# Linear attention: input in four lots, one semaphore per weight, loading stage merged, clips on VectorE, bias sum first on GpSimd

### What does this kernel compute?

```python
def linear_attention_ref(u, Wq, Wk, Wv, Wb, bb, Wo, bo, scale):      # u = layernorm(x); 16 heads of 8
    q, k, v = (u @ Wq.T), (u @ Wk.T), (u @ Wv.T)                     # each split in heads
    beta = clip(sigmoid(u @ Wb.T + bb), 0.8, 0.999)
    phi_q, phi_k = elu(rope(q)) + 1, elu(rope(k)) + 1
    # running states over the 2048 positions, per head and per value feature:
    #   S[t] = beta[t] * S[t-1] + phi_k[t] * v[t];   Z[t] = beta[t] * Z[t-1] + phi_k[t]
    # y[t] = (phi_q[t] . S[t]) / (phi_q[t] . Z[t] + 1e-6)
    # h = y @ Wo.T + bo + u;  result = h / rms(h) * scale
x = x + linear_attention_ref(layernorm(x), ...)
```

### Which lines change?

The loading stage is gone. Its transfers and those of the weights are issued by SyncE in one list during the first layer norm, X in four lots of four tiles, the tables `cos` and `sin` in two parts each, all with semaphores of their own; SyncE doesn't wait for them at the end of that stage. The first use of each waits for it. VectorE clips the decays, after the rotation of the first chunk, and GpSimd adds the bias to U as its first work in linear attention. The copy of the identity to bfloat16 moves behind the rotation of the first chunk.

```diff
--- before.py
+++ after.py
@@ -65,7 +65,7 @@
-def layernorm(nc, G, name, loads, inner, gain=None, shift=None, ahead=None):
+def layernorm(nc, G, name, loads, inner, gain=None, shift=None, ahead=None, arrived=None):
@@ -100,6 +100,8 @@
                 def statistics(i):
+                    if arrived and i % TC == 0:
+                        dve.wait_ge(arrived[0][i // TC], 16)
                     nc.vector.bn_stats(stats[:, i, :], X[:, i, :]).then_inc(S("stats"), 1)
@@ -181,6 +183,8 @@
             def _(pool):
+                if arrived:
+                    pool.wait_ge(arrived[2], 1)
                 for g in range(GROUPS):
@@ -202,6 +206,8 @@
             def _(pe):
+                if arrived:
+                    pe.wait_ge(arrived[1], 16)
                 for i in range(NT):
@@ -226,11 +232,30 @@
         bo, scale = S.sb("bo", [P, P]), S.sb("scale", [P, P])
-        layernorm(nc, G, "ln1", [
-            (wqk[:, :, :], W["la_wqk"]), (wb[:, :], W["la_wb"]), (bb[:, :], W["la_bb"]),
-            (cos[:, :], W["la_cos"]), (sin[:, :], W["la_sin"]), (wv[:, :, :], W["la_wv"]),
-            (pick[:, :, :], W["la_pick"]), (wo[:, :], W["la_wo"]),
-            (bo[:, :], W["la_bo"].to_broadcast([P, P])), (scale[:, :], W["la_scale"].to_broadcast([P, P]))], False)
+        x_view = W["x"].rearrange("(i p) f -> p i f", p=P)
+        nc.gpsimd.memset(mhalf[:, :], -0.5).then_inc(S("half"), 1)
+        def in_order_of_use(sp):
+            for c in range(NC):
+                sp.dma_start(X[:, bass.ts(c, TC), :], x_view[:, bass.ts(c, TC), :]).then_inc(S(f"x{c}"), 16)
+                if c == 0:
+                    sp.dma_start(G["ident"][:, :], W["ident"]).then_inc(S("ident"), 16)
+            sp.dma_start(wqk[:, :, :], W["la_wqk"]).then_inc(S("wqk"), 16)
+            sp.dma_start(cos[:, 0:CH], W["la_cos"][:, 0:CH]).then_inc(S("table0"), 16)
+            sp.dma_start(sin[:, 0:CH], W["la_sin"][:, 0:CH]).then_inc(S("table0"), 16)
+            sp.dma_start(wb[:, :], W["la_wb"]).then_inc(S("wb"), 16)
+            sp.dma_start(bb[:, :], W["la_bb"]).then_inc(S("wb"), 16)
+            sp.dma_start(wv[:, :, :], W["la_wv"]).then_inc(S("wv"), 16)
+            sp.dma_start(bo[:, :], W["la_bo"].to_broadcast([P, P])).then_inc(S("bo"), 16)
+            sp.dma_start(pick[:, :, :], W["la_pick"]).then_inc(S("pick"), 16)
+            sp.dma_start(cos[:, CH:T], W["la_cos"][:, CH:T]).then_inc(S("table1"), 16)
+            sp.dma_start(sin[:, CH:T], W["la_sin"][:, CH:T]).then_inc(S("table1"), 16)
+            sp.dma_start(wo[:, :], W["la_wo"]).then_inc(S("wo"), 16)
+            sp.dma_start(scale[:, :], W["la_scale"].to_broadcast([P, P])).then_inc(S("scale"), 16)
+            sp.dma_start(G["ffn_gain"][:, :], W["ffn_gain"]).then_inc(S("ffn"), 16)
+            sp.dma_start(G["ffn_shift"][:, :], W["ffn_shift"]).then_inc(S("ffn"), 16)
+        layernorm(nc, G, "ln1", [], False, ahead=in_order_of_use, arrived=([S(f"x{c}") for c in range(NC)], S("ident"), S("half")))
         ring = [S.ps(f"acc{k}", [P, CH]) for k in range(8)]
@@ -249,6 +274,10 @@
         with nc.Block() as block:
+            @block.sync
+            def _(sp):
+                sp.wait_ge(S("ffn"), 2 * 16)
             @block.tensor
@@ -281,15 +310,22 @@
+                pe.wait_ge(S("wqk"), 16)
                 queries_keys(0)
+                pe.wait_ge(S("wb"), 2 * 16)
                 for c in range(NC):
                     nc.tensor.matmul(beta_ps[c][:, :], wb[:, :], UT[:, bass.ts(c, CH)], start=True, stop=True).then_inc(S("zb"), 1)
+                pe.wait_ge(S("wv"), 16)
                 for c in range(NC):
...
                         queries_keys(c + 1)
+                    if c == 0:
+                        pe.wait_ge(S("pick"), 16)
                     if c:
+                        if c == 1:
+                            pe.wait_ge(S("wo"), 16)
                         outputs(c - 1)
@@ -324,6 +360,7 @@
+                act.wait_ge(S("wb"), 2 * 16)
                 for c in range(NC):
@@ -342,6 +379,8 @@
                 def rotate(c, n):
+                    if c < 2 and n == 0:
+                        dve.wait_ge(S(f"table{c}"), 2 * 16)
                     dve.wait_ge(S("qk"), 4 * c + n + 1)
@@ -422,6 +461,12 @@
                 rotated(0)
+                dve.wait_ge(S("ident"), 16)
+                nc.vector.tensor_copy(G["identb"][:, :], G["ident"][:, :]).then_inc(S("identb"), 1)
+                for c in range(NC):
+                    dve.wait_ge(S("sigmoid"), c + 1)
+                    b = beta[:, bass.ts(c, CH)]
+                    nc.vector.tensor_scalar(b, b, 0.8, 0.999, ALU.max, ALU.min).then_inc(S("clip"), 1)
                 features(0)
@@ -470,17 +515,14 @@
-                for c in range(NC):
-                    pool.wait_ge(S("sigmoid"), c + 1)
-                    b = beta[:, bass.ts(c, CH)]
-                    pool.tensor_scalar(b, b, 0.8, 0.999, ALU.max, ALU.min).then_inc(S("clip"), 1)
+                pool.wait_ge(S("bo"), 16)
+                pool.tensor_tensor(ub[:, :, :], U[:, :, :], bo[:, :].unsqueeze(1).to_broadcast([P, NT, P]), ALU.add).then_inc(S("ub"), 1)
+                pool.wait_ge(S("scale"), 16)
                 for c in range(NC):
...
                             to_stream(c - 2)
-                        if c == 0 and e == 0:
-                            pool.tensor_tensor(ub[:, :, :], U[:, :, :], bo[:, :].unsqueeze(1).to_broadcast([P, NT, P]), ALU.add).then_inc(S("ub"), 1)
                     if c:
@@ -2316,26 +2358,7 @@
         stored = nc.alloc_semaphore("stored")
-        x_view = W["x"].rearrange("(i p) f -> p i f", p=P)
         out_view = out.rearrange("(i p) f -> p i f", p=P)
-        with Stage(nc, "start") as S:
-            with nc.Block() as block:
-                @block.sync
-                def _(sp):
-                    sp.dma_start(G["X"][:, :, :], x_view).then_inc(S("here"), 16)
-                    sp.dma_start(G["ident"][:, :], W["ident"]).then_inc(S("ident"), 16)
-                    sp.dma_start(G["ffn_gain"][:, :], W["ffn_gain"]).then_inc(S("here"), 16)
-                    sp.dma_start(G["ffn_shift"][:, :], W["ffn_shift"]).then_inc(S("here"), 16)
-                    sp.wait_ge(S("here"), 48)
-                @block.gpsimd
-                def _(pool):
-                    pool.memset(G["mhalf"][:, :], -0.5).then_inc(S("half"), 1)
-                @block.vector
-                def _(dve):
-                    dve.wait_ge(S("ident"), 16)
-                    nc.vector.tensor_copy(G["identb"][:, :], G["ident"][:, :]).then_inc(S("identb"), 1)
         linear_attention(nc, G, W)
...
```

### Where does the old version spend its time?

How to read it: one execution, slowest core, us unless ns; L and a number is a source line. 1 busy time by engine, 2 the same in 40 slices (tenths; PEclk the granted TensorE clock), 3 DMA queues, 4 the chain that set the end, 5 groups by cost and what they waited for, 6 DMA issues and landing times. The chain is left out here.

```text
span 1512.8 us, 30851 instructions; the slowest of 8 cores (1502.7 to 1512.8 us)
## 1 busy us (share of the span) xinstructions
PE 1230.2 (81%) x12590; PEld 700.5 (46%) x12590; DVE 998.0 (66%) x1745; ACT 621.5 (41%) x1216; POOL 416.7 (28%) x416
## 2 busy tenths in 40 slices
PE   3787385999996872889999999966895898999984
PEld 1232154998884541333333333325574443555543
DVE  3899637767755363689988886516753864777733
ACT  1111234000002260567888888842772003445433
POOL 1755505312102042332221111220001560344440
PEclk9898687999985875899999999976997999999996
DMA  4000100000000425200000000003001000000001
GB/s 129 0 0 0 30 0 16 4 3 3 4 2 25 55 42 83 45 3 2 2 3 2 2 2 2 2 2 116 1 1 32 26 27 0 1 2 2 1 1 43
DMA packets 20397, 27.11 MB, mean 18 GB/s; under 512 B 6880, under 2 KB 15904, under 8 KB 19744
## 3 DMA queue, kind: packets, MB, share of 16 engines
q1 hardware_dynamic: 17056, 23.34, 6.6%
q0 software_dynamic: 3200, 1.79, 0.7%
HBM read 16.38 MB, written 0.13 MB: 11 GB/s over the span
## 5 line engine op out<-in xcount | busy, mean ns | idle before, releaser
L1400 DVE TENSOR_REDUCE caq_most<-caq_s 128x2 f32<-128x1024 f32 (+3 forms) x320 | 320.5, 1060 | 72.2 <-PE caq_s L1216 41.5
L1310 ACT ACTIVATE caq_pt<-caq_s 128x512 f32<-128x512 f32 (+3 forms) x640 | 299.7, 535 | 81.5 <-PE caq_s L1249 55.4
L1264 PE MATMUL caq_pv<-caq_pt,ca_vh 128*9 128x256 f32 (+2 forms) x2176 | 171.2, 387 | 0.6 <-ACT caq_pt L1310 0.5
L1241 PE MATMUL caq_s<-ca_qs,ca_ks 64*128 64x512 bf16 (+3 forms) x640 | 138.7, 355 | 18.3 <-ACT caq_pt L1310 8.8
L1216 PE MATMUL caq_s<-ca_ks,ca_qs 64*128 64x512 bf16 (+3 forms) x640 | 121.1, 366 | 29.6 <-PEq L40 22.5
L2248 POOL TENSOR_TENSOR ahead_room<-ahead_room 128x512 f32<-128x512 f32 x56 | 77.6, 1385 | 141.5 <-ACT ahead_room L2227 141.5
L2256 DVE TENSOR_REDUCE bas_most<-bas_s 128x2 f32<-128x1024 f32 x64 | 77.8, 1223 | 39.1 <-PE bas_s L2111 39.1
L2227 ACT ACTIVATE ahead_room<-bas_s 128x1024 f32<-128x1024 f32 x64 | 65.6, 1025 | 89.0 <-PE bas_s L2129 89.0
L1216 PEld LDWEIGHTS caq_s<-ca_ks,ca_qs 64*128 64x128 bf16 x640 | 32.1, 95 | 125.5 <-DVE caq_most L1400 66.2
L1378 POOL TENSOR_TENSOR caq_rden<-caq_sums,caq_minus 128x16 f32<-128x16 f32 x16 | 46.8, 2926 | 152.3 <-ACT caq_sums L1331 152.3
L1241 PEld LDWEIGHTS caq_s<-ca_qs,ca_ks 64*128 64x128 bf16 x640 | 48.3, 94 | 78.3 <-ACT caq_pt L1310 59.2
(11 more groups left out here) (412 smaller groups left out, 2514.8 us busy)
## 6 DMA issues: line engine op xcount, KB each, us to landing
ca_qs<-ca_parts SPq DMA_DIRECT2D x48, 64.0 KB
bak_w<-in_ba_w SPq DMA_DIRECT2D x8, 320.0 KB, 2.9
ca_ks<-ca_parts POOLq DMA_DIRECT2D x24, 64.0 KB, 5.9
ca_ks<-ca_parts SPq DMA_DIRECT2D x24, 64.0 KB
m_up<-in_moe_up SPq DMA_DIRECT2D x2, 640.0 KB, 5.8
m_down<-in_moe_down SPq DMA_DIRECT2D x2, 640.0 KB
la_cos<-in_la_cos SPq DMA_DIRECT2D x1, 1024.0 KB, 9.0
la_sin<-in_la_sin SPq DMA_DIRECT2D x1, 1024.0 KB, 11.2
```

What stands on the lines that cost most here:

```text
L1241: mm = nc.tensor.matmul(s2[job % RING][:, lo:CH], ks[half(h), 2 * q + a, k * P:(k + 1) * P], qs[half(h), 2 * q + a, c * CH + lo:(c + 1) * ...
L1264: mm = nc.tensor.matmul(pv[h * VW:h * VW + USED, lo:hi], vh[:, k, HEADS * q + h, :], pt[n % SLOTS][:, h, lo:hi], start=k == 0 and lo == 0, ...
L1310: nc.scalar.activation(pt[n % SLOTS][:, 2 * a + h, lo:CH], s2[job % RING][:, lo:CH], ACT.Exp, scale=scale).then_inc(S("emptied"), 1)
L1400: nc.vector.tensor_reduce(most[b % 2][:, 2 * a:2 * a + 2, i, k:k + 1], s1[u % UNITS][:, :, 0:T_.width(u)], AX.X, ALU.max).then_inc(S("max" ...
```

### What were the times without the change?

| what | us |
|---|---|
| time before, median of 3 | 1517.58 (1517.44 to 1523.75) |
| the profiled execution | 1514.66 |
| its span, slowest core | 1512.8 (cores 1502.7 to 1512.8) |
| VectorE busy, whole span | 998.0 |
| TensorE busy, whole span | 1230.2 |
| first statistics of the layer norm start | 10.13 |
| last copy of the layer norm ends | 20.80 |
| first matmul of linear attention starts | 29.68 |

### What was expected?

It took the loading stage and the wait for all weights to bound the start, VectorE linear attention from about 50 us; 12.5 + 1.5 + 3.4 = 17.4 us off 1517.6 gave 1500, forecast 1500.5, range 1495 to 1507 (8 in 10).

### Faster or slower?

New time over old: 0.9878, so faster.

The changed kernel takes 1501.63 us (median of 6 runs, 1496.48 to 1520.67) against 1518.92 us before; the ratio is 0.9878, 95% interval 0.9853 to 0.9903. Repeated on two other chips, beside the kernel before, it gave 0.9891 (0.9839 to 0.9943) and 0.9885 (0.9860 to 0.9910). In some executions of either kernel the cores of one die, or of both, run at a visibly lower clock and take longer; the medians above hold them, every ratio and every mean over several executions leaves them out.

The account below looks back on a forecast made before the run.

Parts of the forecast that it names:

- Start of linear attention: First matmul of linear attention near 17.1 us instead of 29.68, by earlier statistics and no wait for weights: 12.5 us gained.
- First matmuls at the higher clock: Linear attention's first matmuls, 0.86 us each at the lower clock, may be quick sooner after little idle time: 1.5 us.
- The bias sum beside the scan: In linear attention, GpSimd's bias sum moved ahead of VectorE's scans gives back 3.4 us: a scan took 4.88 instead of 1.44.
- The clips bind nothing: Clips, 8.82 us on GpSimd, end beside the first scan; on VectorE they fit into 5.5 us of waiting for the exponential.
- Later stages only shift: Stages behind linear attention only move earlier, as nothing waits on absolute time; no gain of their own in the sum.
- The strongest way to no gain: TensorE's mean granted clock falling from 0.896 to 0.885 over 1230 busy us would cost about 15 us, leaving 1515 us.

Follow-up runs that it names:

- loading half: The changed kernel with clips and bias sum back in their old places on GpSimd; 1498.1 us, ratio 0.9921 to the kernel before.
- compute half: The kernel before with clips on VectorE after `rotated(0)` and the bias sum as GpSimd's first work; 1502.5 us, ratio 0.9941.
- the repetition: The changed kernel run again unchanged, beside the kernel before as control on the same chip; 1493.4 us against 1510.3, ratio 0.9885.

### Why was the prediction right?

The forecast was 1500.5 us, and 1501.63 was measured; the range of 1495 to 1507 held it. The main cause is the one named: linear attention no longer waits for its weights, and its loads are issued earlier. The median core starts it at 18.6 us instead of 27.2, and with the loading half of the change alone the kernel took 1498.1 us, 0.9921 of the kernel before on the same chip. But each term of the sum was off. Up to the next layer norm the change is worth 12.4 us (the terms below make 11.6 of them) where the sum had 17.4; that the total is near is luck, because 4.9 us that nobody forecast came behind the first block.

- **Start of linear attention: 12.5 us forecast, 8.6 measured.** This step failed in its size, in two ways. It took 29.68 us for the start before, from the slowest core; the eight cores lie between 25.3 and 29.7, with a median of 27.2, and no later stage makes the cores wait for each other (in that one execution their spans run from 1502.7 to 1512.8 us). And it let the first `ve`, the variance of the layer norm's first tiles, come at 8.9 us, with all of X there by 8 to 9 us in any order of issue. The median is 10.5, because VectorE now waits for the lots of X (1.64 and 1.27 us on the slowest core), the third of which landed at 8.8 us, where all of X had landed by 8.0 before. Of the 8.6 us, 3.1 come from issuing earlier and merging the stages, and 5.4 from not waiting: with all weights awaited the first matmul started at 24.1 us. Later traces of the two kernels gave 8.2 and 7.2 us for the same 8.6.
- **First matmuls at the higher clock: 1.5 us forecast, about 0.6 came.** The eight matmuls of the first chunk take 5.8 us before and 5.2 after in the median (5.2 to 6.6 and 3.7 to 6.7 between the cores). TensorE had been idle for 1.4 us ahead of them instead of 7.1. Six of the eight cores still start them at the lower clock level, 0.85 us apart; the other two have all eight at the higher level, in 3.67 us. Over all traces 5 of 32 cores did so after 1.4 us of idle time, and none of 56 after 5.5 us or more. The Trainium skill, in "TensorE: Matmul & The Clock Gate", Part 1: The HAM clock gate, says that the number of slow matmuls at the start varies from run to run of one kernel; the eight cores here agree, with 4 to 7 slow ones before and 0 to 7 after.
- **A loss that wasn't seen: 0.5 us.** ScalarE now waits for a weight ahead of its first sigmoid, and its table load (1.28 us) sits behind that wait and behind the wait for the matmul; before it ran during the matmuls. From the first matmul of beta to the first sigmoid it is 2.4 us instead of 1.1, of which a quicker row of sigmoids (2.42 us for four instead of 3.26) gives back 0.8. It is 2.4 us with the loading half alone and 1.1 with the compute half alone; that it is this one wait, and not another part of the loading half, was not tested.
- **The bias sum beside the scan: 3.4 us forecast, 2.9 measured.** The mechanism is shown: with only the clips and the bias sum moved, the stretch from the first features to the second chunk's first rotation falls from 11.6 to 8.8 us; with only the loads changed it stays at 11.7. The scan now takes 1.93 us rather than the 1.44 that was assumed. The Trainium skill, in "SBUF — State Buffer", section "SBUF: two separate sides", says that a VectorE operation with two SBUF inputs and a GpSimd operation that reads SBUF exclude each other for a whole instruction. The trace agrees: the scan issued at 49.85 us ended at 54.73, 1.1 us behind the bias sum (53.66), while the product before it, one of whose inputs is in PSUM, took its usual 0.66 us beside the same sum:

```profile
49.27 0.66 DVE L371 TENSOR_TENSOR la_kv<-la_acc,la_phi 128x512 f32<-128x512 f32 x1
```

- **The clips bind nothing.** Right: the first scan follows the features by 2.5 us in every kernel.
- **"Later stages only shift": they gained 5 to 6 us.** This step failed in its mechanism. At the next layer norm the median core was 12.4 us ahead (10.7 in the repetition), in time 17.3 (16.9). The rest lies behind the first block, in code that did not change. No bias of the comparison shows: the kernel before against itself gave 1.0002. It isn't the early start as such: with an idle pause of 8.2 us put back, the kernel kept some 4 us of it, though its next layer norm started at 169.8 us, near that of before. And it isn't tied to one half of the change: the loads alone have 4 us of it, the clips and the bias sum alone 6. Whether it is TensorE's clock is open. On two later chips the mean granted clock is 0.896 in the kernel before; on one of them it is 0.900 in each half of the change and in the kernel with the pause, on the other 0.900 in the changed kernel. But on the first chip it is 0.895 in both, and from the next layer norm to the end the traced execution of the changed kernel is 6.6 us shorter (1329.1 against 1335.7, means of the cores) with the same time at the lower clock level (278 and 277 us). Nor does one stage show it: in the long attention the repetition of the changed kernel was 2.3 us shorter with 3.4 us more at the lower level. An edit without effect on the work, VectorE filling one buffer once more while it waits, gave 0.9977 (0.9955 to 0.9998), with a mean clock of 0.897, so part of the gain may come with any edit of the kernel before. The cause stays open.

The strongest way to no gain was a later drop of the clock; it did not come: 0.895 before and after on the first chip, 0.896 and 0.900 in the repetition.

### What carries over to other kernels?

Where a stage waits for all its loads, look which of them its next consumer needs first, and count apart what comes from issuing earlier and what from not waiting for the last: here 3.1 and 5.4 us. Read marks on all cores, and take the median of them, before a difference goes into a sum; the slowest core alone overstated this one by 2.5 us. Compare the marks with the time: a total that comes out right can hide one term too large and a gain that no term had. A long GpSimd operation on SBUF belongs where VectorE reads PSUM or is idle, and a wait that is put ahead of ScalarE's first function can take its table load along.

### What did the runs show of the hardware?

- The bias sum of 128x2048 takes 4.51 us alone and 5.43 to 5.44 beside VectorE's scans; the scan beside it 4.88 us instead of 1.3 to 2.0. Both orders of issue lose.
- X in four lots lands later as a whole: the third lot was there at 8.77 us (VectorE waited for it), the fourth by 9.87, where before all of X had landed by 8.0 (issued at 0.81, 7.2 us to landing). That the weights issued right behind share the queues with it is the likely reason; no run separated it from the lots themselves.
- After 1.4 us of idle time TensorE had all of its first eight matmuls at the higher clock level on 5 of 32 cores, after 5.5 us and more on none of 56; where it didn't, four to seven of them were slow.
- The mean granted clock of this kernel was 0.896 before and 0.900 with edits that lie in its first tenth, over 11 to 13 executions of the kernel before and 5 to 9 of the changed kernel, of each half and of the kernel with the pause, on two chips, with the time behind the edits about 4 us of 1330 shorter. On a third chip the clock was the same (0.895) and that time was shorter all the same, so the one is not shown to be the cause of the other.
